# Gated cross-attention block: a shorter preparation of batch 0, and three batches' output projection beside the last batch's attention

### What is the reference?

```python
# B, S, SK, D = 4, 512, 1601, 256;  16 heads of 16;  F = 1024
def attn(query, ctx, mask):
    Q, K, V = split_heads(query, Wq, bq), split_heads(ctx, Wk, bk), split_heads(ctx, Wv, bv)
    energy = einsum('bhqd,bhkd->bhqk', Q, K) / sqrt(16)
    energy = where(mask[:, None] == 0, -1e9, energy)        # mask: (4, 512, 1601) int32
    out = einsum('bhqk,bhkd->bhqd', softmax(energy, -1), V)
    return merge_heads(out) @ Wo + bo
x = x + tanh(g_xattn[0]) * attn(layernorm(x), ctx_1024, mask)
h = gelu(layernorm(x) @ bw1.T + b1)                          # bw = mean|w| * sign(w), row-wise
x = x + tanh(g_ffn[0]) * (h @ bw2.T + b2)
```

### What does the change do?

- Batch 0: only the keys and queries of head groups 0 and 1 (job index 0) are prepared ahead of the first C step; groups 2 and 3, the mask sums and the values go between the C steps. Group 0's parts are stored first, and its key stack is loaded block by block as each is stored. Context blocks 2 and 3 and half of the mask get buffers of their own and are loaded at once. The stack rows are filled by GpSimd alone, two bf16 at a time.
- Batches 0 to 2: heads, reciprocals and x are loaded into memory that the last batch's attention no longer reads; scaling and bias run on GpSimd in group 2, projection, residual and layernorm in group 3 of the last batch. `finish` does this for the last batch alone, between its hidden layers, and begins with the transposes of batch 0.

```diff
@@ prepare_jobs
-        return [("w", n, 0) for n in range(2 * DC)]
+        return [("w", n, 0) for n in range(2 * DC)] + [("p", n, 0) for n in range((B - 1) * QT // 2)]
...
-        jobs += [("xT", 0, 0), ("xT", 1, 0), ("q", 0, 0)] + [("k", 1, kb) for kb in blocks] + [("q", 1, 0)] + masks
+        jobs += [("xT", 0, 0), ("xT", 1, 0), ("q", 0, 0)] + masks + [("k", 1, kb) for kb in blocks] + [("q", 1, 0)]
@@ side_work (last batch)
+        for n in range(2 * DC):
+            put(1, 12 + 10 * n, ("J", B, n, 0))
+        put(1, 20, ("PH",))
+        for a in range(B - 1):
+            put(2, 5 + 20 * a, ("PX", a))
+        for n in range((B - 1) * QT // 2):
+            put(3, 5 + 10 * n, ("J", B, 2 * DC + n, 0))
+            put(3, 7 + 10 * n, ("J", B, 2 * DC + n, 1))
+            if n % 2:
+                put(3, 8 + 10 * n, ("PN", n // 2))
+        put(3, 60, ("PS",))
+        put(3, 64, ("PZ",))
@@ first_plan
+    rest = todo.index(("J", 0, job(0, "sum", 0), 0))
+    after = {("k", 0, 2): [("LN", 0)], ("k", 0, 3): [("XN", 0), ("M", 0, 0), ("M", 0, 1)],
+             ("q", 0, 0): [("F",)] + [("M", 0, n) for n in FIRST_MASKS[2:]]}
+    for step in todo[:rest]:
         steps.append(step)
+        if step[3] == matmul_pieces(*JOBS[0][step[2]]) - 1:
+            steps.extend(after.get(JOBS[0][step[2]], []))
+    beside = todo[rest:]
     for m in range(MC):
         steps.append(("C", 0, m))
-        if m % 4 == 3 and tail:
-            steps.append(tail.pop(0))
-    steps.extend(tail)
+        while beside and m >= 2 and (len(todo) - rest - len(beside)) * (MC - 8) < (m - 1) * (len(todo) - rest):
+            steps.append(beside.pop(0))
     steps.append(("T", 0))
@@ SP queue
+                def load_near(n):
...
+                    sp.wait_ge(near_out[n], PARTS * 16)
+                    sp.wait_ge(stack_ready[0], 4)
+                    for r0, r1, s0 in where:
+                        sp.dma_start(stack[r0:r1, :, k0:k0 + kn], src[s0:s0 + r1 - r0, :, k0:k0 + kn]).then_inc(stack_in[0], 16)
...
+                    elif kind in ("k", "q"):
+                        store_parts(0, j, (0,))
+                        if FIRST.index(j):
+                            load_near(FIRST.index(j) - 1)
+                        if kind == "q":
+                            load_near(FIRST.index(j))
+                            for a in FIRST:
+                                store_parts(0, a, (1,))
@@ gpsimd
+                for g in range(NG):
+                    rows = ((kst_rows[g][0:32, :], 0.0), (kst_rows[g][96:P, :], ONES), (qst[g][0:32, :, :], ONES), (qst[g][96:P, :, :], 0.0))
+                    for n, (stack, pair) in enumerate(rows):
+                        nc.gpsimd.memset(stack.bitcast(F32), pair).then_inc(stack_ready[g], 1)
...
@@ vector
-                for g in (0, 1):
-                    stack_rows(nc.vector, v, g)
@@ tensor
+                    elif kind == "p":
+                        a, t = i // 2, i % 2 * 2 + piece
...
+                        for k in range(HALVES):
+                            last = nc.tensor.matmul(ps[:, bank, piece * D:(piece + 1) * D], heads[:, a, k, t * P:(t + 1) * P], w["wo"][:, k, :],
+                                                    start=k == 0, stop=k == HALVES - 1)
@@ scalar
+                    elif kind == "PS":
+                        act.wait_ge(var3_ready, 1)
+                        nc.scalar.activation(rstd3[:, 0, :], rstd3[:, 0, :], ACT.Sqrt).then_inc(std3_ready, 1)
@@ finish, tensor
-                for b in range(B):
-                    project(b)
-                    if b == 1:
-                        transposes(0)
+                transposes(0)
                 for b in range(B):
                     if b + 1 < B:
                         transposes(b + 1)
                     widen(b)
+                    if b == 1:
+                        project()
                     if b:
                         narrow(b - 1)
@@ finish, vector
+                split_xT(0)
...
                 for b in range(B):
                     if b + 1 < B:
                         split_xT(b + 1)
+                    if b == 1:
+                        scale_heads()
                     split_h(b)
+                    if b == 1:
+                        layernorm()
                     if b:
                         add_up(b - 1)
```

More of the change, by code:

```diff
@@ L135, in side_work @@
         put(0, 5, ("FL",))
+        put(0, 20, ("RL",))
         put(0, 40, ("FS", 0))
         put(0, 42, ("FS", 1))
+        put(0, 50, ("RC",))
         put(1, 2, ("FA",))
[L139 to L142, removed]
+        for n in range(2 * DC):
[10 more added lines that the diff above has]
+        put(3, 64, ("PZ",))
     return table
@@ L223 @@
     for _j, (_kind, _i, _kb) in enumerate(JOBS[_b]):
-        by = BY_ACT if _kind in ("cT", "xT", "row", "w") or (_kind in ("k", "q") and _b) else BY_DVE
+        by = BY_ACT if _kind in ("cT", "xT", "row", "w") or (_kind in ("k", "q") and (_b, _i) != (0, 0)) else BY_DVE
         by[(_b, _j)] = len(by)
 SPLITS = [[j for j, x in enumerate(JOBS[b]) if x[0] in ("k", "q")] for b in range(B)]
+FIRST = [j for j in SPLITS[0] if JOBS[0][j][1] == 0]
+BY_POOL = {(b, j): n for n, (b, j) in enumerate((b, j) for b in range(B) for j in SPLITS[b] if not (b == 0 and j in FIRST))}
+K_ROWS = ((0, 16, 0), (32, 64, DH), (64, 96, 0), (96, 112, 0))
+Q_ROWS = ((0, 16, 0), (32, 48, 0), (48, 64, 0), (64, 80, DH), (80, 96, DH), (96, 112, 2 * DH))
+ONES = 1.0 + 16256 / 2 ** 23
 STEPS = 5
@@ L246, in sem @@
             return es.enter_context(nc.semaphore(name))
-        kst = [sb(f"kst{g}", [P, HG, SK], BF16) for g in range(NG)]
+        kst_rows = [w["kst0"] if g == 0 else sb(f"kst{g}", [P, HG * SK], BF16) for g in range(NG)]
+        kst = [rows[:, :].rearrange("p (h c) -> p h c", h=HG) for rows in kst_rows]
         qst = [sb(f"qst{g}", [P, HG, S], BF16) for g in range(NG)]
         vals = sb("vals", [P, 2, KT, VROW])
-        bias = sb("bias", [P, 2, QT, SK], BF16)
+        masks = w["bias"]
+        bias = masks[:, :, :].rearrange("p a (q k) -> p a q k", q=QT)
         probs, outs = sb("probs", [P, PR, HG, S]), sb("outs", [P, 2, S])
@@ L288, in attention @@
         split_step, split_ready = sem("split_step"), sem("split_ready")
-        first_out, parts_out = [sem("first_out0"), sem("first_out1")], [sem("parts_out0"), sem("parts_out1")]
+        near_out, first_out, parts_out = ([sem(f"near_out{n}") for n in range(len(FIRST))], [sem("first_out0"), sem("first_out1")],
+                                          [sem("parts_out0"), sem("parts_out1")])
         row_step, odd_ready, mixed_ready, col_ready, row_out = (sem("row_step"), sem("odd_ready"), sem("mixed_ready"), sem("col_ready"),
@@ L324, in parts_of, with stack_target, first_stored @@
             return kp[:, splits_before(b, j) % 2, :, :]
[L326 to L330, removed]
+        def stack_target(b, g):
+            return (b * STACK_DMAS + (STACK_DMAS if g else FIRST_DMAS)) * 16
+        def first_stored(wait_ge, m):
+            if m == 0:
+                for done in near_out:
+                    wait_ge(done, PARTS * 16)
+            wait_ge(first_out[m], len(FIRST) * PARTS * (m + 1) * 16)
         def last_unit(gi):
             return UNIT[("S", gi, KT - 1, HG - 1)] + 1
-        FIRST_OUT = (len(KEY_BLOCKS) + 1) * 2 * PARTS * 16
         SPLIT_OUT = 2 * PARTS * 16
@@ L380, in parts_stored, with load_mask_row @@
+                def load_mask_row(b, g):
+                    mrow = maskrow_d[b:b + 1, 0:SK].rearrange("a (h c) -> a h c", h=1).to_broadcast([1, HG, SK])
+                    sp.wait_ge(row_out, b * 16 + 16)
+                    sp.dma_start(kst[g][MASK_ROW:MASK_ROW + 1, :, :], mrow).then_inc(stack_in[g], 16)
                 def parts_stored(b, g):
                     if b == 0:
-                        sp.wait_ge(first_out[g // 2], FIRST_OUT)
+                        first_stored(sp.wait_ge, g // 2)
+                    else:
+                        total = sum(len(SPLITS[a]) for a in range(1, b + 1))
+                        sp.wait_ge(parts_out[0], (total + 1) // 2 * SPLIT_OUT)
+                        sp.wait_ge(parts_out[1], total // 2 * SPLIT_OUT)
@@ new lines, in load_stack @@
+                def load_stack(b, g):
+                    gi = b * NG + g
+                    parts_stored(b, g)
+                    if b == 0:
+                        sp.wait_ge(stack_ready[g], 4)
+                    else:
+                        sp.wait_ge(scored, last_unit(gi - NG))
+                    for stack, dram, where in ((kst[g], kparts_d, K_ROWS), (qst[g], qparts_d, Q_ROWS)):
+                        src = dram[gi, :, :, :, :].rearrange("a d h c -> (a d) (h c)")
+                        for r0, r1, s0 in where:
+                            sp.dma_start(stack[r0:r1, :, :].rearrange("p h c -> p (h c)"), src[s0:s0 + r1 - r0, :]).then_inc(stack_in[g], 16)
```

(115 more changed lines are left out.)

290 lines of the change are left out of this document (168 added, 122 removed).

### What does the profiler show before the change?

The page is one execution under the profiler, slowest core; times in us unless marked ns, Lnnn a source line. Parts: engine busy times, 40 slices in busy tenths (PEclk is TensorE's granted clock), DMA queues, the critical chain, the costliest instruction groups (busy, mean ns, idle before and its releaser), DMA issues. The chain is left out here.

```text
span 1111.9 us, 16045 instructions
## 1 busy us (share of the span) xinstructions
PE 882.7 (79%) x4883; PEld 365.6 (33%) x4960; DVE 748.7 (67%) x2513; ACT 562.8 (51%) x1048; POOL 246.3 (22%) x307
## 2 busy tenths in 40 slices
PE   3232377899999699999989989999888988058797
PEld 1111133344323234333224434323223221044556
DVE  7422296786788477678876767888678840059884
ACT  1102004456667455667655566666576778004651
POOL 9200005314500044432004441400001000421000
PEclk8556598999999899999999999999899999588999
DMA  4233961321174342115615200370601000520001
GB/s 138 68 103 109 152 100 50 103 77 49 54 128 70 61 132 76 55 46 120 108 38 134 68 24 20 88 139 2 165 1 23 11 2 11 143 96 0 20 19 39
DMA packets 49533, 78.95 MB, mean 71 GB/s; under 512 B 12700, under 2 KB 38304, under 8 KB 47904
## 3 DMA queue, kind: packets, MB, share of 16 engines
q1 hardware_dynamic: 43424, 69.09, 27.0%
q0 software_dynamic: 2368, 6.43, 1.7%
q10 hardware_dynamic: 3648, 2.30, 0.8%
HBM read 58.04 MB, written 19.55 MB: 70 GB/s over the span
## 5 line engine op out<-in xcount | busy, mean ns | idle before, releaser
L672 DVE CUSTOM_DVE_ANT_0 junk<-ps,bias 128x401 bf16<-128x401 f32 (+1 forms) x1024 | 534.5, 573 | 188.9 <-PE ps L926 185.2
L637 ACT ACTIVATE probs<-ps 128x512 f32<-128x512 f32 (+1 forms) x832 | 445.0, 602 | 265.1 <-PE ps L948 200.7
L926 PE MATMUL ps<-kst,qst 112*128 112x401 bf16 (+1 forms) x1024 | 346.5, 345 | 72.4 <-DMA kst<-maskrow_d 34.4
L948 PE MATMUL ps<-qst,kst 128*128 128x512 bf16 (+1 forms) x759 | 289.6, 388 | 26.4 <-ACT probs L637 12.2
L965 PE MATMUL ps<-probs,vals 128*32 128x512 f32 (+1 forms) x1664 | 224.5, 612 | 0.1
L926 PEld LDWEIGHTS ps<-kst,qst 112*128 112x128 bf16 x1024 | 100.7, 99 | 339.5 <-DVE cmax L672 246.1
L948 PEld LDWEIGHTS ps<-qst,kst 128*128 128x128 bf16 (+1 forms) x832 | 83.1, 101 | 138.8 <-ACT probs L637 68.1
L672 DVE DVE_READ_ACCUMULATOR2_ANT cmax<- 128x1 f32 x1024 | 84.9, 83 | 0.0
L532 POOL TENSOR_SCALAR negmax<-negmax 128x16 f32<-128x16 f32 x16 | 4.5, 279 | 322.7 <-DVE negmax L680 322.6
L514 POOL TENSOR_SCALAR kp<-kf 128x512 bf16<-128x512 f32 (+1 forms) x30 | 39.6, 1322 | 138.7 <-ACT kf L612 138.7
L525 POOL DMA_DIRECT2D heads_d<-outs x16 | 10.2, 635 | 215.8 <-DVE outs L687 215.8
(11 more groups left out here) (127 smaller groups left out, 734.5 us busy)
## 6 DMA issues: line engine op xcount, KB each, us to landing
kst<-kparts_d SPq DMA_DIRECT2D x32, 400.2 KB
kparts_d<-kp SPq DMA_DIRECT2D x108, 64.0 KB
m_s<-in_mask_BxSxS_ik_dram SPq DMA_DIRECT2D x16, 401.0 KB, 4.6
kst<-kparts_d SPq DMA_DIRECT2D x32, 200.1 KB
m_s<-in_mask_BxSxS_ik_dram SPq DMA_DIRECT2D x16, 399.5 KB, 5.1
c_s<-in_ctx_dram SPq DMA_DIRECT2D x12, 512.0 KB, 4.0
qst<-qparts_d SPq DMA_DIRECT2D x96, 64.0 KB
heads_d<-outs POOLq DMA_DIRECT2D x16, 256.0 KB, 2.5
```

The lines of the kernel that those rows point to most:

```text
L637: nc.scalar.activation(probs[0:r, tile % PR, h, :], ps[0:r, BANK_S + n % RING_S, :], ACT.Exp, scale=SCALE).then_inc(exps, 1)
L672: nc.vector.tensor_tensor_reduce(junk[:, n % RING_C, 0:cn], ps[:, BANK_C + n % RING_C, 0:cn], bias[:, b % 2, qt, c0:c0 + cn], 1.0, LOWEST, ...
L926: nc.tensor.matmul(ps[:, BANK_C + n % RING_C, 0:cn], qst[g][0:MAX_ROW, h, qt * P:(qt + 1) * P], kst[g][0:MAX_ROW, h, c0:c0 + cn], start=Tr ...
L948: last = nc.tensor.matmul(ps[0:r, bank, :], kst[g][:, h, kt * P:kt * P + r], qst[g][:, h, :], start=True, stop=not mixed)
```

### How fast was the old version?

| | before |
|---|---|
| time, median of 3 runs | 1110.88 us (1110.07 to 1113.03) |
| the profiled execution: time, span | 1113.65 us, 1111.9 us |
| PE busy | 882.7 us (79%) |
| DVE busy | 748.7 us (67%) |
| ACT busy | 562.8 us (51%) |
| POOL busy | 246.3 us (22%) |
| mean granted TensorE clock | 0.91 |

### Faster or slower?

The edit saved 8.1% of the run time.

The changed kernel took 1021.92 us (median of 4 runs, 1020.08 to 1025.43) against 1111.95 us (1110.07 to 1116.86) in the same session: a ratio of 0.9188, with a 95% interval of 0.9147 to 0.9229. The profiled execution took 1020.54 us with a span of 1018.7 us. The time lay in the stated range of 985 to 1026 us, 20 us above the likeliest value.

The account below looks back on a forecast made before the run. PE and DVE were taken to bound the steady middle, but neither end, where the core mostly waits at the start. Terms: 1111 - 80 + 13 - 54 + 10 = 1000 us; forecast 1002 us, range 985 to 1026 us.

Parts of the forecast that it names:

- The start: Kernel start up to the first score product: scores start near 95 us instead of 175, 80 us less.
- The first C product: At the start: runs at 46 us, with input and projections to 33 us, then the last query part's store and load.
- From the last maximum to the first scores: Before the first score product: 7 us for the maxima, so scores start near 95 us.
- The C stage: Products for the maxima ahead of the scores: 42 us with all small jobs inside, against 39.4 us before.
- The last head group: End of attention: 13 us added, 9 for the added projections and 4 for a square root waiting for DVE's statistics.
- The first GELU: Start of the second block: transposes begin at once, GELU some 10 us into the stage, 54 us less.
- The hidden layers: Finish: the last batch's layernorm and projection move in among them, where DVE is the limit, 10 us back.
- The sum: Whole kernel: 1111 - 80 + 13 - 54 + 10 = 1000 us.
- The rival: SP queue keeps scores at 175 us, projections stall PE on loads, finish gains only 15 us: 1125 us; slower, chance 0.01.

### Why was the prediction right in direction and 20 us low?

**Main cause of the measured 90 us.** Two idle stretches were cut, one at the start and one behind attention, and each is worth its time by itself. With the new start alone the kernel took 1053.4 us (58 us less), with the new finish alone 1080.3 us (31 us less, some 3 of them from shorter fills at its start), with both 1021.9 us. The start brought the first score product from 174.9 to 116.2 us. The finish brought the first GELU from 63.6 to 8.7 us behind the second block's begin and gave 20 us of it back in places named below.

**Where the start's gain lies.** A C product is one of the products whose maxima are taken before the scores. The first one moved from 128.6 to 59.3 us in three parts: the first split (a block of keys cut into bf16 parts) came 17.9 us earlier (34.9 to 17.0), the way from it to the last part of group 0's query was 22.2 us shorter (50.8 to 28.6), and the way from there to the first C product 29.2 us shorter (42.9 to 13.7).

For the first part, DVE's fills are shown as a cause: with the fills of two head groups back on DVE the first split moved by 11.2 us and the time by 8.6 us.

The middle part, in which DVE waited three times about 8 us for mask pieces before, is read from the two traces. The first of these waits, in the kernel before:

```profile
46.45 0.58 DVE L695 TENSOR_SCALAR bias<-m_s 128x802 bf16<-128x802 int32 x1 [8.11 <-DMA m_s<-in_mask_BxSxS_ik_dram]
```

For the third part the number of products ahead of C is ruled out: with them put back ahead of C the first C step came 2.4 us later and the time stayed at 1021.1 us. Three differences are left. Before, SP issued 24 stores in 17.2 us and six more before it could load anything; after, it issued the last six loads of group 0 at 54.9 us and the stores of group 1 behind them. Before, a group's keys were loaded as one stack when all were stored; after, block by block. And before, the load that the first C product waited for last was the mask row's, issued at 118.5 us; after, the first C steps no longer wait for that load. No run undid the early loads, the order of the transfers, the loads by block or the wait for the mask row alone, so the share of each of these is argued, not shown.

**The first C product, put at 46 us (33 for input and projections, 13 for the transfer of the last query part).** This step missed by 13 us: the last query part was ready at 45.6 us, the product ran at 59.3 us. The transfer was sized right (13.7 us). What was missed lies ahead of it. Two waits of the changed kernel:

```profile
12.40 3.75 PE L1077 MATMUL ps<-vals,wk_s 128*128 128x512 f32 x4 [4.59 <-DMA bk_s<-in_L_xattn_bk_dram]
...
31.25 0.21 ACT L795 ACTIVATE rstd<-rstd 128x4 f32<-128x4 f32 x1 [4.51 <-DVE rstd L978]
31.36 0.32 ACT L719 ACTIVATE vals<-ps 128x65 f32<-128x65 f32 x2
```

The key bias (1 KB; median us to landing at the end of the row) in the changed kernel, then in the kernel before:

```profile
bk_s<-in_L_xattn_bk_dram SPq DMA_DIRECT2D x1, 1.0 KB, 10.5
```

```profile
bk_s<-in_L_xattn_bk_dram SPq DMA_DIRECT2D x1, 1.0 KB, 3.9
```

With the early loads in flight, the first key product waited for this bias until 12.4 us, against 7.5 before; that the early loads are the reason is argued, as no run took them out. Then the last context block's transposes were done at 24.3 us, but ACT took them at 31.4 us, because ACT stood in order at a square root that waited for DVE's layernorm. Of that wait 2.7 us was a four-element operation caught behind a GpSimd memset, and moving the memsets away brought the product 3.3 us forward.

**From the last maximum to the first scores, put at 7 us.** It was 14.1 us. Three 4 KB loads took 8.9 us to land, against 2.5 us before, beside the stack loads of groups 2 and 3. With those stack loads put behind the first scores the small loads took 2.7 us and the scores came 6.1 us earlier, but the kernel took 1024.2 us: batch 1's mask then stood behind the stack loads, and DVE waited 8.9 us for it. The C stage was right: 42.8 us for 42.

**The last head group, put at 13 us more (9 for the projections, 4 for a square root between exponentials).** Right in kind: it grew by 10.8 us, from 29.9 to 40.7, in the full change and with the new finish alone. The square root in the changed kernel:

```profile
887.82 1.28 ACT L798 ACT_TABLE_LOAD   x1
889.11 0.21 ACT L798 ACTIVATE m_s<-m_s 128x12 f32<-128x12 f32 x1
889.34 1.28 ACT L782 ACT_TABLE_LOAD   x1
...
892.25 1.06 PE L1169 MATMUL ps<-probs,vals 65*32 65x512 f32 x8 [3.00 <-ACT probs L782]
```

PE stood 3.0 us behind it, which leaves 7.8 us for the 48 product records of the projections; by themselves these took 12.3 us. The stretch ahead of the last head group was 4.3 us shorter than before, which the forecast did not have; with the new finish alone and the old start it was shorter as well (736.2 us), so this small gain is the finish's. Its cause was not looked for.

**The first GELU some 10 us into the second block, 54 us less.** Right: 8.7 us, 54.9 us less.

**The hidden layers, put at 10 us more.** It was 13.7 us. The intervals between the batches' first GELUs grew by 2.6, 9.6 and 1.7 us. The 9.6 us is the last batch's projection and layernorm, as foreseen. DVE's timeline after:

```profile
942.55 1.65 DVE L1337 SCALAR_TENSOR_TENSOR x<-ps_xt,gate,x 128x256 f32<-128x256 f32 x4
...
946.88 1.38 DVE L1348 TENSOR_SCALAR xn<-x,mean_var,rstd 128x256 f32<-128x256 f32 x4
948.17 0.42 DVE L1390 TENSOR_TENSOR y<-ps_y,a2row 128x256 f32<-128x256 f32 x1
```

DVE spends 942.6 to 948.2 us on it, PE waits 4.9 us for DVE to empty its output bank, and ACT loads a table twice (1.28 us each). The 48 products behind PE's wait, in the changed kernel and at the same place of the kernel before, took:

```profile
948.65 6.83 PE ps_y L1449 x48
```

```profile
1046.32 5.41 PE ps_y L1260 x48
```

The mean granted clock there was 0.81 (948 to 957 us), against 1.00 before. The 2.6 us in the first interval were not in the sum: DVE's two-input operations ran at 1.10 us instead of 0.68 while GpSimd added the second bias.

**The sum.** The start was over-estimated by 21 us and the hidden layers' price under-estimated by 4, the price in attention over-estimated by 6.5. That is some 18 of the 22 us between the sum of 1000 us and the measured 1021.9; the rest is mostly the 3 us by which the two traces lie further apart than the medians. The forecast of 1002 us was 2 us above its own sum. That the time fell inside the range was in part luck: without the 6.5 us by which attention came out cheaper than reckoned it would have been 1028 us, above the 1026 of the range. The rival, a start as late as before and PE stalled on the loads of three batches, was put at 1125 us. Its stated terms give 1119, and neither part came about: the scores came at 116.2 us, and before the projections PE stood idle 0.2 us.

### What carries over to other kernels?

When engines are idle at the start, look at which queue issues the transfers, and try the first consumer's stores and loads ahead of everyone else's. Here the number of products ahead of it did not matter; that the order of the transfers did is argued, not shown by itself. A stage that runs alone at the end, with loads on its chain, is worth moving beside an earlier one even where its own work is far from free there: the first GELU came 54.9 us sooner for 10.8 us in the last head group and 13.7 us among the hidden layers. A transfer moved out of one wait stands before another in the same queue (here a mask, for which DVE then waited 8.9 us): name the load that will now come late before moving it.

### What did the runs show of the hardware?

**A DVE operation can stand still while a GpSimd instruction runs.** A four-element operation of the layernorm took 2.70 us and ended with GpSimd's memset; with the memsets moved away it took 0.17 us. Four mask conversions took 8.6 us under memsets and 2.0 us without. The Trainium skill, SBUF — State Buffer, section "SBUF: two separate sides", says that GpSimd and those DVE operations that use the shared port pair hold it under an exclusive lock, and that the one that comes second blocks for the other's whole instruction. The trace agrees: the small operation started at 28.52 us, while the second of two memsets was running, and ended at 31.22 us; the memsets ended at 31.18 us.

**Small loads wait with the large ones of another queue.** ACT's three loads of 4 KB landed after 2.5 us in the kernel before, where no stack loads ran, after 8.9 us beside SP's stack loads in the changed kernel, and after 2.7 us with those stack loads moved behind them. The Trainium skill, DMA: Bandwidth & Descriptors, section "Issuing engines are not separate DMA queues", says that transfers of all issuing engines run on the same 16 DMA engines and interleave. The landing times agree.
